# Two products of one left operand joined into matmuls of 512 columns, in a four-layer graph network

### What is the reference?

```python
def _L3_gnn_ref(x, adj, W):                      # W: (256, 512)
    deg = jnp.sum(adj, axis=-1, keepdims=True)
    agg = jnp.einsum('bij,bjf->bif', adj, x) / jnp.maximum(deg, EPS)
    cat = jnp.concatenate([x, agg], axis=2)
    out = jnp.einsum('bnf,of->bno', cat, W)
    return jax.nn.relu(out)

x = _layernorm(x + _L0_gnn_ref(x, adj, w, a))
x = _layernorm(x + _L1_gnn_ref(x, adj, W1, b1, W2, b2, W3, b3))
x = _layernorm(x + _L2_gnn_ref(x, adj, W, b))
x = _layernorm(x + _L3_gnn_ref(x, adj, W))       # the layer of the change
```

### What was edited?

The two weights of the last layer become one tile `w_neigh_self` of 512 columns. Their products with x3T become one product into a tile `ps_zu` of two banks; each bank holds, for one block of 128 rows, 256 columns of z and 256 of u. The other uses of `ps_l2` and `ps_u` take the two banks of that tile as before. Three orders change with it: ScalarE copies u right behind z, ahead of the exponential of the gate and the norm of x1; VectorE's `rest` of z waits for the copy of u as well; TensorE's a2T product waits for it too, and the joint product waits for v of the graph before.

```diff
-        WS, WN = split("w_self"), split("w_neigh")
+        WNS = split("w_neigh_self", 2 * F)
...
-        ps_s, ps_adj, ps_ex, ps_l0, ps_l1, ps_l1b, ps_l2, ps_u = (
+        ps_s, ps_adj, ps_ex, ps_l0, ps_l1, ps_l1b = (
...
+        ps_zu = ctx.enter_context(nc.psum_tensor("ps_zu", [P, NT, 2, F], F32))
+        ps_l2, ps_u = ps_zu[:, 0], ps_zu[:, 1]
+        ps_z_half, ps_u_half = ps_zu[:, :, 0, :], ps_zu[:, :, 1, :]
...
                     pe.wait_ge(x3T_lo, g + 1)
+                    if live(g - 1):
+                        pe.wait_ge(v_ok, g)
                     if first(g):
                         pe.wait_ge(w_lo["wc"], 2)
-                    product(ps_l2, x3T, WN, z_mm)
-
-                    pe.wait_ge(x3T_lo, g + 1)
-                    if live(g - 1):
-                        pe.wait_ge(v_ok, g)
-                    if first(g):
-                        pe.wait_ge(w_lo["wc"], 2)
-                    product(ps_u, x3T, WS, u_mm)
+                    product(ps_zu.rearrange("p t c f -> p t (c f)"), x3T, WNS, zu_mm)
...
                     if live(g - 1):
                         pe.wait_ge(z_lo, g)
+                        pe.wait_ge(u_ok, g)
                     product(ps_l2, msg, (linkT[slot],), a2T_mm)
...
-                    act.wait_ge(z_mm, g + 1)
-                    copy(z[0][:], ps_l2[:], z_hi)
+                    act.wait_ge(zu_mm, g + 1)
+                    copy(z[0][:], ps_z_half, z_hi)
+                    copy(u_self[:], ps_u_half, u_ok)
...
                     apply_norm(0, x1, x1_ok)
-                if live(t - 4):
-                    g, slot = t - 4, (k - 4) % RING
-                    act.wait_ge(u_mm, g + 1)
-                    copy(u_self[:], ps_u[:], u_ok)
...
                     dve.wait_ge(z_hi, g + 1)
-                    rest(z[1][:], ps_l2[:], z[0][:], z_lo)
+                    dve.wait_ge(u_ok, g + 1)
+                    rest(z[1][:], ps_z_half, z[0][:], z_lo)
```

More of the change, by code:

```diff
@@ L122, in resnorm_gnn_stack @@
         shift = [sb(f"shift{n}", [NT]) for n in range(4)]
-        ps_s, ps_adj, ps_ex, ps_l0, ps_l1, ps_l1b, ps_l2, ps_u = (
+        ps_s, ps_adj, ps_ex, ps_l0, ps_l1, ps_l1b = (
             ctx.enter_context(nc.psum_tensor(n, [P, NT, F], F32))
-            for n in ("ps_s", "ps_adj", "ps_ex", "ps_l0", "ps_l1", "ps_l1b", "ps_l2", "ps_u"))
+            for n in ("ps_s", "ps_adj", "ps_ex", "ps_l0", "ps_l1", "ps_l1b"))
+        ps_zu = ctx.enter_context(nc.psum_tensor("ps_zu", [P, NT, 2, F], F32))
+        ps_l2, ps_u = ps_zu[:, 0], ps_zu[:, 1]
+        ps_z_half, ps_u_half = ps_zu[:, :, 0, :], ps_zu[:, :, 1, :]
         s_bcast = ps_s[:, 0, :]
@@ L142, in resnorm_gnn_stack @@
         (adjT_mm, s_mm, ExT_mm, l0_mm, a1T_mm, h1_mm, sup2_mm, h2_mm, sup3_mm, o3_mm, a2T_mm, agg_mm, x3T_mm,
-         z_mm, u_mm, v_mm) = (
+         zu_mm, v_mm) = (
             sem(n) for n in ("adjT_mm", "s_mm", "ExT_mm", "l0_mm", "a1T_mm", "h1_mm", "sup2_mm", "h2_mm",
-                "sup3_mm", "o3_mm", "a2T_mm", "agg_mm", "x3T_mm", "z_mm", "u_mm", "v_mm"))
+                "sup3_mm", "o3_mm", "a2T_mm", "agg_mm", "x3T_mm", "zu_mm", "v_mm"))
         (adjT_ok, rowsum_ok, gate_tanh, gate_ok, x1_ok, x2_ok, x3_ok, x4_ok, ExT_hi, a1T_hi, h1_full, sup2_hi,
@@ L479, in round_w1_w2_wc @@
                 act.wait_ge(wc_turned, 2)
-                copy(WS[0][:], ps_l2[:], w_hi["wc"])
-                copy(WN[0][:], ps_u[:], w_hi["wc"])
+                copy(WNS[0][:, :, F:2 * F], ps_l2, w_hi["wc"])
+                copy(WNS[0][:, :, 0:F], ps_u, w_hi["wc"])
             def round_w3_wg():
@@ L502, in step @@
                     act.wait_ge(x3T_mm, g + 1)
-                    copy(x3T[0][:], ps_l2[:], x3T_hi)
+                    copy(x3T[0][:], ps_l2, x3T_hi)
                 if live(t):
@@ L578, in step @@
                         act.wait_ge(agg_mm, g)
-                    copy(a2T[0][:], ps_l2[:], a2T_hi)
+                    copy(a2T[0][:], ps_l2, a2T_hi)
                 if live(t - 2):
@@ L690, in rest_wc @@
                 dve.wait_ge(w_hi["wc"], 1)
-                rest(WS[1][:], ps_l2[:], WS[0][:], w_lo["wc"])
+                rest(WNS[1][:, :, F:2 * F], ps_l2, WNS[0][:, :, F:2 * F], w_lo["wc"])
                 dve.wait_ge(w_hi["wc"], 2)
-                rest(WN[1][:], ps_u[:], WN[0][:], w_lo["wc"])
+                rest(WNS[1][:, :, 0:F], ps_u, WNS[0][:, :, 0:F], w_lo["wc"])
             def rest_w3_wg():
@@ L770, in step @@
                     dve.wait_ge(x3T_hi, g + 1)
-                    rest(x3T[1][:], ps_l2[:], x3T[0][:], x3T_lo)
+                    rest(x3T[1][:], ps_l2, x3T[0][:], x3T_lo)
                 if live(t - 1):
@@ L851, in step @@
                     dve.wait_ge(a2T_hi, g + 1)
-                    rest(a2T[1][:], ps_l2[:], a2T[0][:], a2T_lo)
+                    rest(a2T[1][:], ps_l2, a2T[0][:], a2T_lo)
                 if live(t - 4):
```

### Where does the old version spend its time?

The page is one execution under the profiler, slowest core; times in us unless marked ns, Lnnn a source line. Parts: engine busy times, 40 slices in busy tenths (PEclk is TensorE's granted clock), DMA queues, the critical chain, the costliest instruction groups (busy, mean ns, idle before and its releaser), DMA issues. The chain is left out here.

```text
span 781.0 us, 16681 instructions
## 1 busy us (share of the span) xinstructions
PE 693.6 (89%) x5332; PEld 654.6 (84%) x5332; DVE 688.1 (88%) x1873; ACT 538.8 (69%) x1160; POOL 543.8 (70%) x777
## 2 busy tenths in 40 slices
PE   6778999989998999989999899998999899999984
PEld 5677888889887988878888888888888789889984
DVE  6668999979998999979999799998999899998652
ACT  5467777778776687757777677776877577776632
POOL 3667777868776787767778677776877677786431
PEclk7799999999999999999999999999999999999997
DMA  7001011111001111101111110111111010000000
GB/s 235 28 29 29 27 42 42 42 42 40 27 13 42 41 40 41 40 2 40 40 41 41 42 40 1 40 41 41 40 41 40 2 47 7 14 14 15 14 15 27
DMA packets 29060, 28.18 MB, mean 36 GB/s; under 512 B 2256, under 2 KB 28752, under 8 KB 29008
## 3 DMA queue, kind: packets, MB, share of 16 engines
q1 hardware_dynamic: 29008, 27.67, 11.0%
HBM read 19.27 MB, written 8.39 MB: 35 GB/s over the span
## 5 line engine op out<-in xcount | busy, mean ns | idle before, releaser
L470 ACT ACTIVATE x<-res,shift,rstd 128x256 f32<-128x256 f32 x256 | 140.4, 597 | 73.9 <-POOL shift L1014 34.4
L1005 POOL TENSOR_TENSOR res<-agg,x 128x512 f32<-128x512 f32 x32 | 52.1, 1629 | 87.5 <-ACT agg L616 87.5
L679 DVE BATCH_NORM_STATS2 stats<-res 128x6 f32<-128x256 f32 x256 | 95.3, 413 | 11.6 <-POOL res L1005 11.3
L616 ACT ACTIVATE agg<-agg 128x512 f32<-128x512 f32 x32 | 20.3, 635 | 84.4 <-DVE agg L881 84.4
L934 POOL TENSOR_TENSOR h2T_lo<-h2T_full,h2T_hi 128x512 fp32r<-128x512 f32 x32 | 44.9, 1402 | 43.5 <-ACT h2T_hi L465 43.5
L934 POOL TENSOR_TENSOR x_lo<-x_in,x_hi 128x512 fp32r<-128x512 f32 x32 | 64.7, 2021 | 3.2 <-DVE x_hi L669 3.2
L845 DVE SCALAR_TENSOR_TENSOR esum_terms<-gate,adj_in 128x256 f32<-128x256 f32 x64 | 55.8, 906 | 0.0
L290 PE MATMUL ps_l<-wg_hi,a2T_hi 128*128 128x256 f32 x128 | 38.9, 304 | 17.7 <-DVE a2T_lo L673 17.7
L831 DVE SCALAR_TENSOR_TENSOR link_terms<-adj_in,eye 128x256 f32<-128x256 f32 x64 | 53.9, 881 | 0.0
L866 DVE SCALAR_TENSOR_TENSOR res<-pre_relu,x 128x512 f32<-128x512 f32 x32 | 48.4, 1512 | 1.1
L290 PE MATMUL ps_l<-w_hi,ExT_hi 128*128 128x256 f32 x128 | 42.5, 332 | 6.8 <-DVE ExT_lo L673 6.8
(11 more groups left out here) (170 smaller groups left out, 3341.5 us busy)
## 6 DMA issues: line engine op xcount, KB each, us to landing
x_in<-in_x_dram SPq DMA_DIRECT2D x32, 256.0 KB, 2.7
adj_in<-in_adj_dram SPq DMA_DIRECT2D x32, 256.0 KB, 3.0
out_dram<-x SPq DMA_DIRECT2D x32, 256.0 KB, 3.0
w_raw<-in_L_gnn_W_dram SPq DMA_DIRECT2D x3, 256.0 KB, 6.8
wc_raw<-in_L_gnn_W_dram SPq DMA_DIRECT2D x1, 512.0 KB, 6.3
w_raw<-in_L_gnn_w_dram SPq DMA_DIRECT2D x1, 256.0 KB, 2.7
wg_raw<-in_L_gnn_W_dram SPq DMA_DIRECT2D x1, 256.0 KB, 7.2
b_rows<-in_L_gnn_b_dram SPq DMA_DIRECT2D x2, 128.0 KB, 4.8
```

Source lines behind the costliest of these rows:

```text
L470: ins = act.activation(dst[:, rt, :], res[n][:, rt, :], ACT.Identity, bias=shift[n][:, rt:rt + 1], scale=rstd[n][:, rt:rt + 1])
L616: act.activation(agg[:], agg[:], ACT.Tanh).then_inc(agg_tanh, 1)
L679: ins = dve.bn_stats(stats[n][:, rt, :], res[n][:, rt, :])
L1005: pool.tensor_tensor(res[2][:], agg[:], x2[slot % 2][:], ALU.add).then_inc(res_ok[2], 1)
```

### How fast was the old version?

| what | value |
|---|---|
| median of 3 runs | 780.71 us (779.9 to 782.68) |
| the profiled execution, its span | 781.0 us |
| mean granted TensorE clock | 0.966 of full speed |
| TensorE matmul / weight load busy | 693.6 us (89%) / 654.6 us (84%) |
| VectorE busy | 688.1 us (88%) |
| ScalarE busy | 538.8 us (69%) |
| GpSimd busy | 543.8 us (70%) |

### What happened to the run time?

Faster: a run takes 4.3% less time than it did.

The changed kernel took 747.91 us (median of 4 runs, 746.36 to 749.85) where the kernel before took 781.56 (median of 4 runs as well): a ratio of 0.957, 95% interval 0.9548 to 0.9597, so faster by 4.3%, about 34 us or 1.05 us per graph.

The account below looks back on a forecast made before the run. VectorE's fixed list of work was taken to order a step. Per graph, 0.95 us of idle time less 1.1 us returned in link_terms gave -0.15 us, about 5 us in all: 777 us predicted, between 764 and 803.

Parts of the forecast that it names:

- TensorE gains at most 0.1 us per graph from twelve matmuls of 512 columns instead of 24 of 256.: In the products giving z and u on TensorE: twelve matmuls stream the same columns as 24, saving at most 0.1 us per graph.
- VectorE stands idle 0.95 us per graph ahead of z_lo.: Ahead of z_lo on VectorE: waiting for the joint product and u's copy costs about 0.95 us per graph, 30 us over 32.
- x_lo runs in that idle time, and link_terms gets 1.1 us back.: GpSimd's x_lo beside VectorE's link_terms: x_lo runs alone, both halves take 0.42 us, returning 1.1 us.
- So the sum is -0.15 us per graph.: Over one graph: 0.95 us idle less 1.1 us returned gives -0.15 us, about 5 us in all, 776 to 777 us.
- VectorE's list does set the step: Across a step: VectorE's fixed list of work orders it, busy 88% of the span; other engines feed and wait for it.
- The strongest rival: Shifted ScalarE copies move GpSimd's later passes onto other VectorE work, losing the 1.1 us: 811 us; no separate chance given.
- The price of idle time that buys nothing: VectorE ahead of z_lo: the full 0.95 us per graph stays, 811 us, or some 795 if half of it does.

### Why the prediction had the direction and not the size

The main cause of the measured 34 us: the later z leaves VectorE idle about 1.05 us per step, GpSimd's pass x_lo runs undisturbed in that time, and VectorE then reaches three of its next passes ahead of GpSimd instead of behind it. The passes that had been held up are shorter by 79 us in all (link_terms 53.9 to 25.5 us, esum_terms 55.8 to 27.7, the residual sum of the last layer 48.4 to 25.8), against 36 us more idle time. With the order of the copies and waits changed alone, and the two products left separate, the kernel took 754.87 us against 782.49; with x_lo pushed back beside link_terms in the changed kernel it took 824.41. With nothing but VectorE's wait added it took 769.89: that frees the first two passes, and the third, the residual sum, needs the later ScalarE as well.

The direction was little more than a guess in the forecast: 0.45 for faster against 0.42 for slower, on a sum of 5 us. That it came true is in part luck.

Below, an ordinary step is one that does not close a pass of the hardware loop; its length is the distance from one z_lo to the next.

- *TensorE gains at most 0.1 us per graph from twelve matmuls of 512 columns instead of 24 of 256.* About right. From the start of the product to the start of the next one TensorE took 2.90 us instead of 2.94. What joining the matmuls gives the whole kernel is the step from the order alone (ratio 0.9636) to the full change (0.9573), some 5 us or 0.15 us per graph. The two ratios come from different sessions and their intervals nearly touch, so this is a rough figure; an ordinary step, 20.96 us with the order alone and 20.85 with the full change, gives 0.11. The fall of 27 us in TensorE's busy time is mostly no gain: it fell by 20 us with the order alone and all 5332 matmuls left.
- *VectorE stands idle 0.95 us per graph ahead of z_lo.* Right: 1.05 us in one step of the trace after, 41.0 us over 32 graphs. As a price it was real: with x_lo pushed back beside link_terms, so that the idle time bought nothing, an ordinary step of the changed kernel took 23.34 us instead of 22.2, and the kernel 42 us more than before.
- *x_lo runs in that idle time, and link_terms gets 1.1 us back.* Right: its two halves take 0.41 us each, where the second took 1.52 before.
- *So the sum is -0.15 us per graph.* Here the prediction failed: it ended the sum at the first collision and took the later meetings of VectorE and GpSimd only as a risk, at nothing in the sum. They stood in the trace of the kernel before, at 1.50 us for half of esum_terms and 1.62 for the residual sum, and both go the same way. Counted from z_lo's start, GpSimd's h2T_lo begins at 3.73 us before and 3.86 after, nearly the same; VectorE's second half of esum_terms begins at 3.94 before, behind it, and at 3.03 after, ahead of it. The 1.1 us won in link_terms wins the next 1.1 us, and these bring VectorE to the residual sum at 4.88 instead of 6.87, ahead of GpSimd's x_b at 5.10. Three collisions, 3.0 us, against 1.05 of idle time would give -1.95 us per step. An ordinary step went from 22.2 to 20.85 us, so about 0.6 was lost again. The starts on VectorE in one such step show where: 0.13 in linkT, which now starts before GpSimd's eT_lo has ended (mean 685 to 795 ns), 0.19 ahead of x_parts_lo and 0.18 ahead of agg, where VectorE now comes early and waits, and 0.09 more ahead of z_lo. VectorE's list does set the step, as the prediction said: it was busy for 21.6 of 22.18 us in such a step before, and for 19.0 of 20.84 after, with the idle time ahead of z_lo as most of the rest.
- *The strongest rival: the shifted copies move GpSimd's passes onto other work, and the time is 811 us.* It happened only in linkT, 3.5 us over the run; no other VectorE pass grew by as much as 1 us. The price of idle time that buys nothing was sound in kind and low in size: with x_lo beside link_terms all three collisions came back, and the kernel took 824 us. The shift of ScalarE in fact helps. With the idle time alone and ScalarE unshifted, x_b still began ahead of the residual sum, which took 1.54 us on average, and the kernel took 769.89.

The Trainium skill, in "SBUF — State Buffer", section "Who interferes with whom", says that a VectorE instruction with two SBUF inputs contends with a GpSimd instruction that reads SBUF, and that "Issue order, not op shape, decides who blocks". The traces agree in the main: link_terms, esum_terms and the residual sum, all with two SBUF inputs, are held when GpSimd started ahead of them, by 0.09 to 0.94 us in the steps looked at, and z_lo, with one input in PSUM, takes 0.69 us beside x_lo as without it. One row does not fit an order by recorded starts: before, the first half of link_terms started 0.60 us behind x_lo and took 0.42 us all the same, unheld. VectorE's eT_full had started together with x_lo, which took 2.18 us instead of 1.28; so GpSimd was the one held there, until the second half of link_terms came, and why only until then is not shown.

The clock is no part of it: in the ordinary steps compared here the granted TensorE clock was 1.00 before and after, the upper of its two levels, 2.4 GHz. Over the whole span its mean was 0.966 before and 0.982 after, and 0.982 also in the run that took 824 us.

One thing stays open in part. The step that closes a pass of the hardware loop took about 25.1 us before and 22.9 after; some 1.4 us of that difference is the same as in every step. The remaining 0.9 (six such steps, some 5 us) shows in one wait: ahead of the first layer's residual sum VectorE waited 7.7 us in all for TensorE's product before and 1.9 after. Why TensorE is less late there was not shown.

### What carries over to other kernels?

Where, as here, passes of VectorE and of GpSimd with two SBUF operands each run side by side, the order in which they start is a quantity to be planned: list them with their start times, and look for a VectorE pass that has two lengths and starts just behind a GpSimd pass when it is long. When a change shifts one of them, follow the shift through all later pairs of the step, since time won at one pair decides who is ahead at the next; a short idle time can then pay for itself.

### What did the runs show of the hardware?

- A VectorE pass with two SBUF inputs that started while a GpSimd pass was running (link_terms, esum_terms, the residual sum and linkT) was in most cases held until that pass had ended. In all five traces such a pass, when held, ended 0.27 to 0.29 us behind the end of GpSimd's pass if it had 256 columns per partition, and 0.54 to 0.56 if it had 512, wherever in GpSimd's pass it had started. So with 1.19 to 1.25 us of GpSimd's pass left, a pass of 0.42 us took about 1.5.
- The reverse costs GpSimd: x_lo took 2.18 us instead of 1.28 where VectorE's eT_full had started at the same time, and x_b 1.75 instead of 1.29 (the shortest it takes) where it started 0.22 us behind the residual sum.
- The collisions come back by themselves. The kernel before met all three in 26 of the 28 steps that hold all three passes (22.2 us each where no pass of the loop closes). In the other two, right behind the end of a loop pass, it met only the last and took 20.7 to 20.8 us, with no change to the kernel; in the very next step all three were there again.
- A matmul of 512 columns with its own weight load started every 0.232 us, two of 256 every 0.236 (0.118 each): the wider matmul saves somewhat under 2% of the product's time (2.90 us instead of 2.94).
